# New issue orders with few fillers, moved weight loads, and a last block with Silu and a factor that needs no power

### What does this kernel compute?

```python
x = x + gamma * attention_8_heads(layernorm(x), ctx, ctx)          # over the 64 rows, 8 rows per head
x = x + routed_and_shared_experts(layernorm(x))                    # silu(x wg) * (x wu) wd, H=256, I=128
x = x + Wo (xn - attention(Wq xn, Wk ctx, Wv ctx))                 # xn = layernorm(x)
h = silu(bitlinear(layernorm(x), w1)) * bitlinear(layernorm(x), w2)  # 704 wide
x = x + bitlinear(h, w3)

def bitlinear(x, w):
    xn = x * rsqrt(mean(x * x) + 1e-6)
    scale = 127 / clip(max|xn|, 1e-5)
    xq = clip(round(xn * scale), -128, 127) / scale
    s = 1 / clip(mean|w|, 1e-5)
    return xq @ (clip(round(w * s), -1, 1) / s).T
```

### Which lines change?

All five engines get new lists. TensorE's has 7 fillers of unit 0 where there were 24, and 5 of unit 3 where there were 24, on places of their own. In SyncE's list the first expert weight group comes third, the third group stands behind the projection weights, and the down weights (0L9) stand behind group 5. In the quantised block, the scale of the rounding, 127 / (largest magnitude) in the unnormalised values, is computed from the magnitude alone, with a floor; the power of GpSimd now feeds only the factor that scales the results. For unit 3 alone ScalarE computes Silu in place of Tanh, and VectorE's first product of each half is left out; a one-column Silu is issued ahead. The squares are written to buffers of the second attention instead of the one that takes the rounded values. The diff, with the lists cut:

```diff
@@ ORDER @@
     "SP": """
-    0N0 0N1 1N1 2N0 0L2 1N0 0L0 0L1 0I1 0L3 2N1 0L9 0L4 3N0 0L6 0L5 0L7 0L8 2A2 2A3 0I0 3N1 2P0 0L10 0L11 1M0
-    3A2 2M0 3A3 1G0 3P0 2G0 3M0 3G0 0D25 1D25 2D25 3D25
+    0N0 0N1 0L0 1N0 1N1 0L1 0I1 0L2 2N0 2N1 0L3 3N1 0L4 3N0 0L5 0L9 0I0 0L6 2A2 2A3 0L7 0L8 2P0 0L10 0L11 1M0 2M0
+    3A2 3A3 1G0 3P0 2G0 3M0 3G0 0D25 1D25 2D25 3D25
     """,
...
     "PE": """
-    0K0 0W0 0W1 0O0 0O1 0H0 0C2 0H2 1C2 0H4 0H6 1K0 0W2 0W3 0W4 0W5 0M0 0W6 0X0 0W7 0W8 0W9 0W10 0X2 0V0 0X4 0V1
-    0X6 0W11 0V2 1H0 0V3 1H2 0W12 0G0 0W13 2K0 0W14 1H4 0W15 0W16 0W17 0W18 0W19 0W20 1H6 0W21 0R1 0R3 1M0 2H0
-    0E0 0E1 1X0 0T0 0W22 0W23 0S0 0T1 1X2 1V0 0E2 1X4 0E3 0T2 0Z0 2H2 0Z1 0E4 2H4 0T3 0Z2 0E5 2H6 0Z3 0T4 1V1
...
-    3E7 2C7 3T6 1D11 3Z3 2C10 1D12 3E8 1D14 3Z4 3T7 3Z5 3T8 3Z6 3Z7 3Z8 2D11 2D12 3W0 3W1 3C3 2D14 3C4 3W2 3W3
-    3W4 3W5 0D25 3C6 3C7 3C9 3C8 1D24 3W6 2D24 3W7 1D25 3W8 3D11 3D12 3D14 2D25 3W9 3W10 3W11 3W12 3W13 3W20 3W21 3W22 3W23 3W24 3W25 3W26 3W27 3W28 3W29
-    3D24
-    3D25
+    0O0 0O1 0K0 0C2 0H0 0W31 0W33 0H2 1C2 0H4 0H6 1K0 0M0 0W30 0X0 0X2 0V0 0X4 0V1 0X6 0V2 1H0 0V3 1H2 0W34 0G0 1H4
+    2K0 1H6 0R1 0R3 1M0 2H0 0E0 0E1 1X0 0W32 0W0 0T0 0S0 0W20 0T1 1X2 0E2 1V0 1X4 0E3 0Z0 0T2 2H2 0E4 0Z1 2H4 0T3
...
+    2C6 3E7 2C7 3T6 1D11 3Z3 2C10 1D12 3Z4 3E8 1D14 3Z5 3T7 3Z6 3T8 3Z7 2D11 3Z8 2D12 3C3 2D14 3C4 0D25 3C6 3W35 3C7
+    3C9 3C8 1D24 2D24 1D25 3W0 3D11 3D12 3D14 3W20 3W32 3W34 2D25 3D24 3D25
     """,
...
@@ -141,6 +137,9 @@
     HR = HID - (HK - 1) * P
     HA = HK // 2
     ROOT = float(HID) ** 0.5
+
+
+    SMALLEST = (QUANT_EPS * (LN_EPS * RMS_EPS) ** 0.5, QUANT_EPS / ROOT * RMS_EPS ** 0.5)
     NH1 = 8
     NW = L // NH1
     assert UB * D == P and L == 2 * P and DH == 8 and NH1 % 2 == 0 and NE % 2 == 0
@@ -735,6 +734,9 @@
                 if k == 6:
                     act.wait_ge(pt_ready.sem, pt_ready.at(u))
                     act.copy(pT[p][:, 0:2 * P], score_buffer(u, "C", 6)[:, 0, 0:2 * P]).then_inc(pt_copied[0].sem, 1)
+                    if u == NU - 1:
+
+                        act.activation(spare[:, :], mhalf[:, :], ACT.Silu)
 
             def last_block(u, k):
                 p = u % 2
@@ -748,12 +750,13 @@
                     if c == 0:
                         act.wait_ge(gate_scale.sem, gate_scale.at(u))
                     act.activation(hid[p][:, c * HC:(c + 1) * HC], score_buffer(u, "D", k)[:, 0, 0:HC],
-                                   ACT.Tanh, scale=rs[p][:, 0, 6:7]).then_inc(th2_ready.sem, 1)
+                                   ACT.Tanh if u < NU - 1 else ACT.Silu, scale=rs[p][:, 0, 6:7])\
+                       .then_inc(th2_ready.sem, 1)
                 if k in (16, 28):
                     half = int(k == 28)
                     piece = slice(half * HC, (half + 1) * HC)
                     act.wait_ge(hc_ready.sem, hc_ready.at(u, half))
-                    act.activation(qv[p][:, piece], hid[p][:, piece], ACT.Square,
+                    act.activation((ssub, pT)[half][p][:, 0:HC], hid[p][:, piece], ACT.Square,
                                    accum_out=rs[p][:, 1, half:half + 1]).then_inc(ss_ready.sem, 1)
                 if k == 24:
                     for i, (a, b) in enumerate(((0, HA), (HA, HK - 1))):
@@ -1015,16 +1018,16 @@
                 c = [column(which, u, i) for i in range(8)]
                 dve.wait_ge(chain.sem, last[u])
                 if step == 0:
+                    ins = dve.tensor_scalar(c[5], c[3], SMALLEST[which], 1.0 / 127.0, ALU.max, ALU.mult)
+                if step == 1:
+                    ins = dve.reciprocal(c[5], c[5])
+                if step == 2:
                     ins = dve.tensor_scalar(c[4], c[3], c[2], QUANT_EPS / (1.0, ROOT)[which], ALU.mult, ALU.max)
-                if step == 1:
-                    ins = dve.reciprocal(c[5], c[4])
-                if step == 2:
-                    ins = dve.scalar_tensor_tensor(c[5], c[5], 127.0, c[2], ALU.mult, ALU.mult)
                 if step == 3:
                     ins = dve.tensor_scalar(scratch, src, c[5], MAGIC, ALU.mult, ALU.add)
                 if step < 4:
                     last[u] = chain.mark(ins)
-                    if step == 0:
+                    if step == 2:
                         scaled[u] = last[u]
                 else:
                     dve.tensor_scalar(dst, scratch, MAGIC, 127.0, ALU.subtract, ALU.min).then_inc(ready.sem, 1)
@@ -1043,14 +1046,14 @@
                     dve.wait_ge(chain.sem, last[u])
                     last[u] = magnitude(u, w[p][:, :], column(0, u, 3))
                 if 4 <= k <= 8:
-                    if k == 4:
+                    if k == 6:
                         dve.wait_ge(d_rs.sem, d_rs.at(u))
                     quantise(0, u, k - 4, w[p][:, :], qv[p][:, 0:L], qb[p], qb_ready)
                 if k == 9:
                     if u == 0:
                         dve.wait_ge(wscale_ready.sem, 1)
                     dve.wait_ge(chain.sem, scaled[u])
-                    dve.tensor_scalar(c[6], c[4], 0.5 / 127.0, wmean[:, 0:1], ALU.mult, ALU.mult)\
+                    dve.tensor_scalar(c[6], c[4], (0.5 if u < NU - 1 else 1.0) / 127.0, wmean[:, 0:1], ALU.mult, ALU.mult)\
                        .then_inc(gate_scale.sem, 1)
                     both_scaled[u] = chain.mark(dve.tensor_scalar(c[7], c[4], 1.0 / (127.0 * ROOT), wmean[:, 1:2],
                                                                   ALU.mult, ALU.mult))
@@ -1068,7 +1071,10 @@
                     else:
                         if half == 0:
                             dve.wait_ge(chain.sem, both_scaled[u])
-                        dve.wait_ge(hg_ready.sem, hg_ready.at(u, half))
+                        if u < NU - 1:
+                            dve.wait_ge(hg_ready.sem, hg_ready.at(u, half))
+                        else:
+                            dve.wait_ge(th2_ready.sem, th2_ready.at(u, half))
                         dve.wait_ge(up_ready.sem, up_ready.at(u, half))
                         dve.scalar_tensor_tensor(piece, piece, c[7], both[:, 1, 0:HC], ALU.mult, ALU.mult)\
                            .then_inc(hc_ready.sem, 1)
@@ -1084,7 +1090,7 @@
                     dve.scalar_tensor_tensor(column(1, u, 7), column(1, u, 0), RMS_EPS, column(1, u, 1), ALU.add, ALU.add)\
                        .then_inc(ms_ready.sem, 1)
                 if k in (18, 19, 20, 21, 22, 26, 27):
-                    if k == 18:
+                    if k == 20:
                         dve.wait_ge(rms_ready.sem, rms_ready.at(u))
                     piece = slice(HA * P, HID) if k > 22 else slice(0, HA * P)
                     quantise(1, u, k - 18 if k <= 22 else k - 23, hid[p][:, piece], qv[p][:, piece], hb[p][:, piece],
@@ -1132,8 +1138,6 @@
 
                 if u > 0 and k == 20:
                     pe.wait_ge(hc_ready.sem, hc_ready.at(u, 1))
-                if u > 0 and k == 26:
-                    pe.wait_ge(rms_ready.sem, rms_ready.at(u))
                 idle = Y[:, 3 * P:4 * P] if u == 0 else OD[:, 0:P]
                 pe.matmul(idle, ones[:, :], ones[:, :], start=True, stop=True)
```

More of the change, by code:

```diff
@@ L50 @@
     "SP": """
-    0N0 0N1 1N1 2N0 0L2 1N0 0L0 0L1 0I1 0L3 2N1 0L9 0L4 3N0 0L6 0L5 0L7 0L8 2A2 2A3 0I0 3N1 2P0 0L10 0L11 1M0
-    3A2 2M0 3A3 1G0 3P0 2G0 3M0 3G0 0D25 1D25 2D25 3D25
+    0N0 0N1 0L0 1N0 1N1 0L1 0I1 0L2 2N0 2N1 0L3 3N1 0L4 3N0 0L5 0L9 0I0 0L6 2A2 2A3 0L7 0L8 2P0 0L10 0L11 1M0 2M0
+    3A2 3A3 1G0 3P0 2G0 3M0 3G0 0D25 1D25 2D25 3D25
     """,
     "POOL": """
-    0I0 0A0 0I1 0I2 1A0 0I3 2A0 0U0 0U1 0U2 0U3 0U4 0U5 0U6 0U7 0U8 3A0 0R0 0C0 1R0 2R0 0D2 1C0 0D17 3R0 2C0 1D2
-    2D2 1D17 3C0 2D17 3D2 3D17
+    0I0 0I1 0A0 0I2 0I3 1A0 0U0 0U1 0U2 0U3 2A0 0U4 0U5 0U6 0U7 0U8 3A0 0R0 0C0 1R0 2R0 0D2 1C0 0D17 3R0 2C0 1D2 2D2
@@ L57 @@
+    1D17 3C0 2D17 3D2 3D17
     """,
     "ACT": """
[L59 to L66, removed]
+    0A2 0A3 0U0 1A2 0O0 0U1 1P0 0K0 1A3 0C2 1P1 2A2 0U2 0U3 1C2 1P2 0U4 0U5 1K0 0X0 0X1 0X2 2A3 0X3 0X4 0X5 0X6 0X7
+    0U6 0G0 0U7 0U8 3A2 2K0 0R2 0R3 0Q0 0E0 0Q1 0E1 1X0 1X1 0T0 1X2 1X3 0T1 0E2 1X4 1X5 0E3 0T2 3A3 0E4 0T3 0T4 0E5
@@ new lines @@
+    0E6 1X6 1X7 0T5 1G0 2X0 0T6 2X1 0E7 0E8 2X2 2X3 0T7 0T8 2X4 2X5 2X6 2X7 0C3 1R2 2G0 1R3 1E0 0C5 1E1 0C6 0Q3 1T0
+    1E2 1T1 2C2 1E3 1T2 0Q4 1E4 1T3 3K0 0Q5 1E5 1T4 1E6 2R2 1T5 1E7 1T6 2R3 1T7 1E8 0D11 2E0 0D12 0D14 1T8 0D16 2E1
+    2T0 3X0 3X1 2E2 2T1 3X2 3X3 2T2 2E3 3X4 3X5 2T3 3X6 3X7 2E4 3G0 1C3 2E5 2T4 0D28 1C5 2E6 1C6 2T5 2T6 2E7 3C2 2E8
+    3R2 2T7 3R3 2T8 3E0 3E1 3T0 3T1 3E2 3E3 0D24 3T2 3T3 2C3 3E4 3E5 3T4 2C5 3T5 3E6 2C6 3E7 1D11 3T6 1D12 3E8 1D14
+    3T7 1D16 1D28 3T8 2D11 2D12 3C3 2D14 2D16 2D28 3C5 3C6 1D24 2D24 3D11 3D12 3D14 3D16 3D28 3D24
@@ L67 @@
     """,
     "DVE": """
[L69 to L78, removed]
@@ L79 @@
-    3C6 2D20 2D21 2D26 3C7 2D22 2D27 3C10 3D0 3D3 3D4 3D5 3D6 3D7 1D23 3D8 3D9 1D25 2D23 3D10 3D12 3D13 3D14
-    3D15 3D16 3D17 3D28 3D18 3D19 3D20 3D21 3D22 3D26 3D23 3D27 2D25 3D25
```

(33 more changed lines are left out.)

### Where does the old version spend its time?

How to read it: one execution, slowest core, us unless ns; L and a number is a source line. 1 busy time by engine, 2 the same in 40 slices (tenths; PEclk the granted TensorE clock), 3 DMA queues, 4 the chain that set the end, 5 groups by cost and what they waited for, 6 DMA issues and landing times.

```text
span 223.0 us, 3939 instructions; the slowest of 8 cores (218.6 to 223.0 us)
## 1 busy us (share of the span) xinstructions
PE 196.8 (88%) x1384; PEld 141.3 (63%) x1384; DVE 164.7 (74%) x450; ACT 111.1 (50%) x232; POOL 38.5 (17%) x43
## 2 busy tenths in 40 slices
PE   1877599997689999979999999999999999977784
PEld 0755475476556766646767777666867777855563
DVE  4697940369995997386899998623788679999873
ACT  3446468640688328675653335854552433433341
POOL 7427844570000000010000100000000010110100
PEclk9999755567889999999999999999999999999999
DMA  6999999639320002150100000001000000000001
GB/s 117 267 319 297 201 261 266 151 120 273 114 74 3 0 3 76 47 144 2 47 3 1 0 9 0 1 3 25 24 0 3 0 1 1 3 0 24 0 26 47
DMA packets 10139, 16.46 MB, mean 74 GB/s; under 512 B 2024, under 2 KB 7560, under 8 KB 9864
## 3 DMA queue, kind: packets, MB, share of 16 engines
q1 hardware_dynamic: 8856, 14.64, 23.7%
q10 hardware_dynamic: 1264, 1.57, 3.0%
HBM read 12.44 MB, written 2.88 MB: 69 GB/s over the span
## 4 chain that ended last, share of the span: by engine, by line
PE 56%; DVE 25%; DMA 5%; SPq 5%; issue 4%; ACT 3%; POOL 1%; ACTq 0%; DVEq 0%
PE GU L1293 17%; PE Y L1313 7%; PE OD L1244 7%; DVE mneg L864 6%; SPq L524 4%; DVE taken L896 3%; PE GU L1301 3%; PE S L1220 3%; DMA proj<-in_w_proj 2%; PE GU L1325 2%; PE S L1188 2%; DMA taken<-od_sb 2%; PE OD L1138 2%; PE Y L1138 2%; PE S L1256 1%
## 5 line engine op out<-in xcount | busy, mean ns | idle before, releaser
L1293 PE MATMUL GU<-wgu_h,yT_split 128*128 128x512 f32 (+1 forms) x144 | 52.9, 416 | 0.4
L1313 PE MATMUL Y<-wd,work 128*128 128x256 f32 x136 | 35.1, 384 | 0.1
L1293 PEld LDWEIGHTS GU<-wgu_h,yT_split 128*128 128x128 f32 x144 | 27.4, 195 | 9.7 <-issue 2.3
L864 DVE TENSOR_REDUCE mneg<-S 128x4 f32<-128x1024 f32 x27 | 32.2, 1219 | 1.8 <-PE S L1188 1.5
L647 ACT ACTIVATE E<-S 128x1024 f32<-128x1024 f32 x30 | 29.7, 1026 | 7.3 <-PE S L1220 4.8
L1293 PE MATMUL GU<-wgu_l,yT_split 128*128 128x512 f32 (+1 forms) x72 | 28.0, 390 | 0.0
L1313 PEld LDWEIGHTS Y<-wd,work 128*128 128x128 f32 x136 | 23.9, 190 | 4.1 <-issue 0.8
L684 ACT ACTIVATE work<-GU 128x256 f32<-128x256 f32 (+1 forms) x36 | 13.4, 373 | 23.8 <-PE GU L1293 23.8
L941 DVE SCALAR_TENSOR_TENSOR work<-work,GU 128x256 f32<-128x256 f32 (+1 forms) x36 | 14.5, 402 | 12.5 <-ACT work L684 12.2
L693 ACT COPY work<-GU 128x256 f32<-128x256 f32 (+1 forms) x36 | 13.0, 361 | 21.2 <-PE GU L1301 20.8
L569 POOL TENSOR_TENSOR wgu_l<-late,wgu_h 128x1024 fp32r<-128x1024 f32 (+1 forms) x9 | 20.0, 2235 | 9.7 <-ACT wgu_h L605 9.6
(11 more groups left out here) (206 smaller groups left out, 336.7 us busy)
## 6 DMA issues: line engine op xcount, KB each, us to landing
late<-in_w_gu SPq DMA_DIRECT2D x8, 512.0 KB, 7.5
wd<-in_w_d SPq DMA_DIRECT2D x1, 2176.0 KB, 12.5
aug<-rows SPq DMA_DIRECT2D x8, 192.0 KB
late<-in_w SPq DMA_DIRECT2D x1, 1408.0 KB, 7.9
rows<-xs SPq DMA_DIRECT2D x4, 256.0 KB, 4.6
aug<-rows ACTq DMA_DIRECT2D x4, 192.0 KB
taken<-od_sb SPq DMA_DIRECT2D x24, 32.0 KB, 1.9
late<-in_w SPq DMA_DIRECT2D x1, 640.0 KB, 5.4
```

The lines of the kernel that those rows point to most:

```text
L864: dve.tensor_reduce(dst, score_buffer(u, "H", k)[:, :, :].rearrange("p v (c l) -> p v c l", c=2), AX.X, ALU.max, negate=True).then_inc(s1_ ...
L1293: ins = pe.matmul(GU[m % 2][:, 0:width], b[:, c, :], a[:, at:at + width], start=(i == 0), stop=(i == len(parts) - 1))
L1313: ins = pe.matmul(Y[:, 0:L], hT[m % 3][:, i * P:(i + 1) * P], wd[:, e, :], start=(e == 0), stop=(e == NX - 1))
```

### What were the times without the change?

| | before |
|---|---|
| median of 3 runs | 225.36 us (225.26 to 225.38) |
| the profiled execution | 224.92 us |
| span of its slowest core (of 8: 218.6 to 223.0) | 223.0 us |
| TensorE busy | 196.8 us (88%) |
| VectorE busy | 164.7 us (74%) |
| ScalarE busy | 111.1 us (50%) |
| GpSimd busy | 38.5 us (17%) |
| chain that ended last: TensorE / VectorE / DMA | 56% / 25% / 5% |

### What did the forecast say?

TensorE was taken to set the pace where most of the change acts. From 225.4 us, minus 2.5 (head fillers), 0.5 (projection weights) and 2.0 (tail), plus 1.0 (clock), gave 221.4 us, range 217.5 to 225.2.

### What happened to the run time?

The edit cost 1.7% of the run time.

The changed kernel takes 229.38 us (median of 4 runs, 226.82 to 229.97) against 225.31 us before in the same comparison: ratio 1.0168, 95% interval 1.0113 to 1.0224. It is slower, and its runs scatter over 3 us where the four of before agree within 0.3 us (thirteen later runs of before lie between 224.1 and 225.7 us).

The account below looks back on a forecast made before the run.

Parts of the forecast that it names:

- the condition that the attention work behind them is ready: Head, 30 to 40 us: removing fillers gives 3.4 us only if following attention work is ready and TensorE's clock stays half.
- the middle: Stretch between head and tail: it keeps its work, and nothing was counted for its new order.
- let the splits end sooner: Down weights queued behind expert groups: splits end sooner, clear of the experts' earlier start; no separate size given.
- The fillers of the head, 2.5 us: TensorE, 30 to 40 us: removing unread products gives 3.4 us, counted as 2.5 because some becomes waits for exponentials.
- three pieces of the chain: Head fillers on TensorE, products of ones that nobody reads: 2.01, 0.72 and 0.72 us, 3.4 us if removed.
- The projection weights, 0.5 us: Head: they wait behind one weight group fewer, and their consumer stands behind the operand rows; 0.5 us gained.
- The tail, 2.0 us: Last unit: Silu, the factor without power and removed fillers ahead of the last transposes gain 2.0 us in all.
- the code (Silu, and the factor without the power): Tail: Silu takes about 1.1 us off VectorE for both halves; the factor removes waits of 0.55 us each.
- The wait for GpSimd's power: Tail, between largest magnitude and rounding: removing this wait saves 0.55 us each time.
- the 3.54 us of fillers: Tail, directly ahead of the last transposes: these fillers go, so nothing else holds the transposes.
- The clock, 1 us: TensorE before the first experts and in the tail: gaps may keep or put it at half speed; 1 us lost.
- strongest way to a slower kernel: Clock half some 10 us longer in the head and throughout the tail: 226.5 us; slower overall given 0.10.

### Why was the prediction wrong?

I forecast 221.4 us. The changed kernel took 229.4 us against 225.3 us before.

**The main cause.** In the first 40 us ScalarE's new list puts two waits on the same data, the rows of unit 1 on their way through memory, ahead of work that TensorE needs at once. The first is the cast of unit 2's context, which reuses the buffer that the transfer reads: ScalarE idled 7.8 us for it on the slowest core, ahead of copies that free a score buffer, and TensorE stood 8.0 us. The second is the fetch of those rows, ahead of another such copy and of the first exponentials. The first exponential of the attention came at 35.75 us instead of 30.05 (medians of the cores). With both waits moved behind the work that doesn't need them, on ScalarE and (the cast's low half) on VectorE, and two casts of weights moved with the second, the kernel took 222.8 us, under the 224.8 us of before. With the first alone moved it took 227.1 us, since ScalarE then stopped at the second. With the waits left where they are and the 2.2 MB of down weights sent later, so that the rows land sooner, it took 224.9 us. The wait and the bytes that prolong it are two ends of one cause.

**What made it a loss of the metric.** On the median core the delay only cancelled what the later stretches gained: it spans 222.3 us, for 221.8 us before. The slowest core spans 226.6 for 223.0 us, and there a second collision came on top: two small operations of VectorE on the maxima, now late, ran beside GpSimd's splits and took 4.5 us, against 0.4 us on cores where they ran clear of them. That these 4.1 us set the time of the other three executions too isn't shown, as only one was profiled. Where the cast alone was moved, this pair took 0.4 us on every core; the median core stayed at 222.1 us, and the kernel gained 2.3 us. The collision isn't the loss by itself: with the down weights sent later the pair still took 2.8 to 3.6 us on six cores, and the kernel took 224.9 us.

**The step that failed: ScalarE's new order in the head has no term in the sum.** The prediction took the head's gain from fillers removed, on the condition that the attention work behind them is ready. It spoke of SyncE's queue and of the middle ("I count nothing for its order"), and said nothing of ScalarE's list in the head. There the loss lies, and there the condition fails: from 30 to 40 us TensorE was busy 3.40 us on the slowest core, where it had been busy all 10. The profile of before showed the danger. ScalarE came to the cast and still idled 1.30 us for the rows, so there was no slack: a copy that a new list puts behind this wait can't start before the transfer ends. A comparison of the two lists of ScalarE between its first weight cast and its first exponential would have shown both steps ahead of the copies.

**The down weights: "let the splits end sooner" failed.** The prediction saw only the expert groups that move ahead of the down weights. The last split began at 50.4 to 56.4 us on three cores looked at, for 45.1 to 46.3 us before, as GpSimd idled 23 to 29 us for ScalarE's casts that feed the splits, for 9 to 10 us before. And the load now goes out at 13.7 us on the slowest core, beside the rows (13.6 to 16.3 us). On one core ScalarE's fetch stood until 29.9 us for rows sent at 14.7 us. Before, the down weights had been sent at 9.4 us.

**The fillers of the head, 2.5 us: too large.** The prediction took this from three pieces of the chain, 3.4 us in all. With the 24 fillers put back the stretch from the first exponential to the first expert product grew by 1.45 us (26.9 to 28.35), and the kernel's time didn't change beyond its scatter (228.9 against 229.4 us). In the kernel with both waits moved, the stretch was 28.2 us, as long as with fillers, at a mean clock of 0.90 against 0.94 before. So the gain is between nothing and 1.5 us.

**The projection weights, 0.5 us: on some cores, and lost at the wait.** TensorE got the projection products earlier (10.4 against 13.2 us on the slowest cores). Unit 0's third pair of score products began there at 21.4 us in both kernels, since the first scores began later (14.9 against 12.0 us). They stand behind the low half of unit 1's context, which VectorE's new list puts ahead of unit 0's operand rows. It took 2.32 us on the slowest core, beside a split of GpSimd, and 0.28 us on core 4, where it began 0.3 us ahead of the split. On core 4 that third pair began at 19.7 us, 1.9 us earlier than before (21.6 us). ScalarE's second wait then took this back: the first exponential came at 35.9 us there.

**The tail, 2.0 us: right in size, and its split was not.** From the last expert product to the end the slowest core takes 30.3 us instead of 32.4. The prediction gave the code (Silu, and the factor without the power) most of it. With the code alone, and the lists of before, the kernel took 224.87 us against 224.93, and that stretch was 31.9 us: 0.5 us, though the fillers kept there may hide more. The rest comes from the tail's order and its missing fillers, together. Two terms were read too high from the profile of before. The wait for GpSimd's power was put at its whole length, 0.55 us, twice, but before unit 3's last rounding VectorE idled 0.22 us for it and 0.23 us for the squares that it needs, and before the first rounding about 0.1 us in all. And the 3.54 us of fillers held the last transposes back by some 0.5 us, as the values came only at 217.9 us and the transposes began at 218.4 us. So that the sum of 2.0 us came true is partly luck.

**The clock, 1 us: not the cause, and not measured by itself.** The mean granted clock fell from 0.94 to 0.90, but it is 0.90 as well in the kernels with the waits moved (222.8 us) and the down weights later (224.9 us). On the slowest cores TensorE was at 0.50 of full speed, the 1.2 GHz level, from 30 to 40 us in both kernels. No run changed the clock alone, so what it costs stays open. The prediction's strongest way to a slower kernel was the clock, for 226.5 us. The kernel did get slower, by another way and by more.

### What carries over to other kernels?

When the order of an engine that works strictly by its list is changed, list its waits on transfers first, and for each ask what stands behind it and who waits for that; here two such waits ahead of copies cost as much on the median core as all removed work gave, and more on the slowest. A wait that still ends with 1 us of idle time is a wall: about that much work may be moved ahead of it for nothing, and nothing that others wait for may be moved behind it. Judge a large load's new place in the queue by the small transfers that other engines send at that moment. Where the metric is the slowest core, look at the median core too: it tells a delay of all cores from a collision of a few.

### What was unexpected of the hardware?

A cast and a subtraction of 32 columns on VectorE, which take 0.18 and 0.19 us on core 0, took 2.24 and 2.27 us on the slowest core of the changed kernel, 4.1 us more on its chain (4.51 less 0.37). VectorE on core 2, and GpSimd's splits at the same time:

```profile
33.19 4.64 POOL L568 TENSOR_TENSOR wgu_l<-late,wgu_h 128x1024 fp32r<-128x1024 f32 x2 [1.12 <-ACT wgu_h L604]
33.33 2.24 DVE L878 CAST work<-mneg 128x32 fp32r<-128x32 f32 x1
...
35.60 2.27 DVE L879 TENSOR_TENSOR work<-mneg,work 128x32 fp32r<-128x32 f32 x1
37.93 0.29 PEld L1202 LDWEIGHTS GU<-ident,work 128*128 128x128 f32 x2 [6.80 <-DVE work L879]
```

The same two on core 0 of the changed kernel, with no split beside them:

```profile
32.14 0.18 DVE L878 CAST work<-mneg 128x32 fp32r<-128x32 f32 x1
32.35 0.19 DVE L879 TENSOR_TENSOR work<-mneg,work 128x32 fp32r<-128x32 f32 x1
```

The two splits last 4.64 us together, 2.32 us each, and each VectorE instruction began just after one of them and ended with it. The Trainium skill, "SBUF — State Buffer", section "Who interferes with whom", calls the ports that VectorE and GpSimd share an exclusive lock, held for the whole instruction, so that the later one fully blocks. The trace agrees: 2.24 and 2.27 us for 0.18 and 0.19 us of work. It goes with the spread between the cores of this execution: the delay of the rows shifted this pair into the splits on cores 2 and 3 (4.5 and 3.4 us) and not on the other six, whose spans are 226.6, 225.5 and at most 222.4 us. A small shift decides it: on core 7 the pair ended at 33.07 us and the split began at 33.09 us. Whether it also makes the scatter between executions isn't shown.

A transfer that ScalarE sends can be made late by what SyncE sends beside it: the rows' second side took 15.2 us from its issue on core 4, and with the down weights sent later the fetch that waits for both sides went out 7.5 us after the last of them had been issued (16.5 to 24.0 us on core 6).
